# An odd head's turned probabilities: sixteen direct transfers in place of a store and four reads

### Which function is being tuned?

```python
q = einsum('bsh,he->bse', x, w_q).reshape(b, s, GROUPS, HPG, KVC)   # 4 groups x 4 heads of 128
k, v = split(einsum('bsh,he->bse', x, w_kv))                        # one k and v for each group
scores = where(causal, einsum('bqgpd,bkgd->bgqpk', q, k) * SCALE, -inf)
probs = softmax(scores)
ctx = einsum('bgqpk,bkgd->bqgpd', probs, v).reshape(b, s, HEADS * KVC)
x = layernorm(x + einsum('bse,eh->bsh', ctx, w_dense))              # x: 4 x 512 x 512
x = layernorm(x + ffn(x))                                           # 512 -> 2048 -> 512
```

### Which lines change?

Heads go in pairs of an even and an odd one. The even head keeps the way over memory. The odd head's sixteen blocks (32 partitions x 320 elements) go from `turned` straight to `pt_lo`, one transfer each: ten from SyncE's queue and six from ScalarE's at the start of the following head (all sixteen from SyncE's for the last head). VectorE writes an even head into `turned` once all sixteen of the odd head before have landed. ScalarE's cast of the even head of a pair moves ahead of the casts of the weight pieces.

```diff
-TURNS = 4
+TURNS = (4, 16)
+FROM_SP = 10
...
+        SQUARES = [(a, kb) for kb in range(4) for a in range(4)]
+        def square(a, kb):
+            return (pt_lo[32 * kb:32 * kb + 32, 1, a * PER_A:(a + 1) * PER_A].bitcast(F32),
+                    turned[32 * a:32 * a + 32, kb * PER_A:(kb + 1) * PER_A])
...
-        aside = nc.dram_tensor("aside", (2, P, PW), F32).ap()
+        aside = nc.dram_tensor("aside", (P, PW), F32).ap()
...
-            def send(head, pairs, par):
-                sp.wait_ge(turn_landed[par], 16 * TURNS * (pairs + 1))
+            def send(head, pairs):
+                sp.wait_ge(turn_landed[0], 16 * TURNS[0] * (pairs + 1))
                 sp.sem_inc(sp_passed, 1)
                 sp.wait_ge(turn_done, head + 1)
-                sp.dma_start(aside[par], turned[:]).then_inc(turn_sent[par], 16)
+                sp.dma_start(aside, turned[:]).then_inc(turn_sent, 16)
...
+            def straight(head):
+                sp.wait_ge(ctx_ready, START + head - 1)
+                sp.sem_inc(sp_passed, 1)
+                sp.wait_ge(turn_done, head + 1)
+                for a, kb in SQUARES[:FROM_SP if head < G * N - 1 else TURNS[1]]:
+                    to, of = square(a, kb)
+                    sp.dma_start(to, of).then_inc(turn_landed[1], 16)
...
                     if n % 2:
-                        read_back(head - 1, head // 2, 0)
-                    send(head, head // 2, n % 2)
+                        read_back(head - 1, head // 2)
+                        straight(head)
+                    else:
+                        send(head, head // 2)
                     for p in soon[head]:
                         keep_v(p)
-                    if n % 2:
-                        read_back(head, head // 2, 1)
...
+                    if n % 2 == 0 and g * N + n:
+                        act.wait_ge(ctx_ready, START + g * N + n - 2)
+                        act.wait_ge(turn_done, g * N + n)
+                        for a, kb in SQUARES[FROM_SP:]:
+                            to, of = square(a, kb)
+                            act.dma_start(to, of).then_inc(turn_landed[1], 16)
                     for p in late[g * N + n]:
                         turn_high(p)
...
+                    if n % 2 == 0 and g * N + n:
+                        pt_high((g * N + n) // 2 - 1, 0)
                     pieces_high(g, n)
...
                     if n % 2 == 0 and g * N + n:
-                        pt_high((g * N + n) // 2 - 1, 0)
                         pt_high((g * N + n) // 2 - 1, 1)
...
-                    if head:
-                        dve.wait_ge(turn_sent[1 - par], 16 * ((head - 1) // 2 + 1))
+                    if n % 2:
+                        dve.wait_ge(turn_sent, 16 * (head // 2 + 1))
+                    elif head:
+                        dve.wait_ge(turn_landed[1], 16 * TURNS[1] * (head // 2 + 1))
                     turn(head, par, 0)
```

More of the change, by code:

```diff
@@ L317, in layer @@
         resid_loaded = [[sem(f"resid_loaded{b}{t}") for t in range(QT)] for b in range(B)]
-        turn_sent = [sem(f"turn_sent{p}") for p in range(2)]
+        turn_sent = sem("turn_sent")
         turn_landed = [sem(f"turn_landed{p}") for p in range(2)]
@@ L505, in _ @@
             for par in range(2):
-                sp.sem_inc(turn_landed[par], 16 * TURNS)
+                sp.sem_inc(turn_landed[par], 16 * TURNS[par])
             for piece in first[:1] + x_pieces[:KT] + first[1:2] + v_pieces[2:] + v_pieces[:2] + first[2:4]:
@@ L531, in fetch_v, with read_back @@
                              v_aside[b][:, :, t, g * P:(g + 1) * P]).then_inc(v_landed, 16)
-            def send(head, pairs, par):
-                sp.wait_ge(turn_landed[par], 16 * TURNS * (pairs + 1))
+            def send(head, pairs):
+                sp.wait_ge(turn_landed[0], 16 * TURNS[0] * (pairs + 1))
                 sp.sem_inc(sp_passed, 1)
                 sp.wait_ge(turn_done, head + 1)
-                sp.dma_start(aside[par], turned[:]).then_inc(turn_sent[par], 16)
-            def read_back(head, pairs, par):
-                sp.wait_ge(ctx_ready, START + head // 2 * 2)
+                sp.dma_start(aside, turned[:]).then_inc(turn_sent, 16)
+            def read_back(head, pairs):
+                sp.wait_ge(ctx_ready, START + head)
                 sp.sem_inc(sp_passed, 1)
-                sp.wait_ge(turn_sent[par], 16 * (pairs + 1))
+                sp.wait_ge(turn_sent, 16 * (pairs + 1))
                 for kb in range(4):
                     sp.dma_start(
-                        in_quarters(pt_lo[32 * kb:32 * kb + 32, par, :], 0, PER_A).bitcast(F32),
-                        aside[par].rearrange("(a s) (kb c) -> kb s a c", a=4, kb=4)[kb]).then_inc(turn_landed[par], 16)
+                        in_quarters(pt_lo[32 * kb:32 * kb + 32, 0, :], 0, PER_A).bitcast(F32),
+                        aside.rearrange("(a s) (kb c) -> kb s a c", a=4, kb=4)[kb]).then_inc(turn_landed[0], 16)
+            def straight(head):
[5 more added lines that the diff above has]
+                    sp.dma_start(to, of).then_inc(turn_landed[1], 16)
             def load_ffn(m, at):
@@ L941, in pt_high @@
             def pt_high(pairs, par):
-                act.wait_ge(turn_landed[par], 16 * TURNS * (pairs + 2))
+                act.wait_ge(turn_landed[par], 16 * TURNS[par] * (pairs + 2))
                 for lo, hi in HALVES:
```

### What does the profiler show before the change?

One profiled execution on the slowest core, in us unless ns is written; L12 is line 12 of the kernel. 1 busy time (PEld: TensorE's weight loads), 2 busy tenths in 40 slices (PEclk: granted clock), 3 DMA queues, 4 the chain that ended last, 5 costly groups with the idle time before them and its releaser, 6 DMA issues.

```text
span 1048.1 us, 15023 instructions
## 1 busy us (share of the span) xinstructions
PE 1024.0 (98%) x4774; PEld 852.2 (81%) x4774; DVE 814.9 (78%) x2217; ACT 512.4 (49%) x1234; POOL 477.2 (46%) x370
## 2 busy tenths in 40 slices
PE   9999999999999999999999999889999999999997
PEld 7888888877888888887888888778888888888885
DVE  6688677787898988898898999865576697478776
ACT  6565446455565655564654564443423442332443
POOL 5246223434343434343344453351279674657632
PEclk9999999999999999999999999999999999999999
DMA  7977676676666665766564555511021012011013
GB/s 261 294 251 218 207 231 206 207 230 192 191 190 182 180 213 170 195 198 181 146 217 145 152 165 148 166 45 41 1 64 58 1 41 61 20 32 50 11 41 121
DMA packets 95807, 149.89 MB, mean 143 GB/s; under 512 B 9200, under 2 KB 60400, under 8 KB 95728
## 3 DMA queue, kind: packets, MB, share of 16 engines
q1 hardware_dynamic: 88816, 136.35, 43.1%
q10 hardware_dynamic: 6912, 12.59, 4.2%
HBM read 94.37 MB, written 54.53 MB: 142 GB/s over the span
## 4 chain that ended last, share of the span: by engine, by line
PE 72%; DVE 12%; DMA 6%; issue 3%; SPq 2%; POOL 2%; ACT 2%; POOLq 0%; DVEq 0%; ACTq 0%
PE ps L1589 53%; PE ps L1803 10%; PE ps L1623 7%; DMA aside<-turned 2%; DVE probs L1294 2%; DVE turned L1305 2%; SPq L546 2%; DMA resid_late<-in_x 1%; DVE qt_lo L1153 1%; DVE negmax L1332 1%; ACT probs L1050 1%; DMA vals<-v_aside 1%; DMA fraw<-in_w_gate 1%; DVE probs L1327 1%; POOL raw L704 1%
## 5 line engine op out<-in xcount | busy, mean ns | idle before, releaser
L680 POOL TENSOR_TENSOR pt_lo<-pt_lo,pt_hi 128x512 fp32r<-128x512 f32 (+1 forms) x128 | 200.3, 1594 | 335.8 <-ACT pt_hi L945 335.6
L1050 ACT ACTIVATE probs<-probs,negmax 128x128 f32<-128x128 f32 (+3 forms) x256 | 141.9, 556 | 172.3 <-DVE negmax L1332 172.0
L1589 PE MATMUL ps<-xt_hi,wa_hi 128*128 128x512 f32 x352 | 138.3, 393 | 2.7 <-DVE raw L1278 2.7
L1589 PE MATMUL ps<-xt_lo,wa_hi 128*128 128x512 f32 x352 | 138.4, 393 | 0.0
L1589 PE MATMUL ps<-xt_hi,wa_lo 128*128 128x512 f32 x352 | 137.7, 391 | 0.0
L1305 DVE STREAM_TRANSPOSE turned<-probs 128x256 f32<-128x256 f32 (+1 forms) x384 | 133.3, 377 | 2.9 <-DMA aside<-turned 0.4
L1294 DVE TENSOR_SCALAR probs<-probs,rinv 128x128 f32<-128x128 f32 (+3 forms) x256 | 123.9, 506 | 0.0
L704 POOL TENSOR_SCALAR raw<-fraw,nthr 128x512 f32<-128x512 f32 x48 | 85.2, 1780 | 60.2 <-issue 32.2
L945 ACT CAST pt_hi<-pt_lo 128x512 fp32r<-128x512 f32 (+1 forms) x128 | 86.5, 725 | 52.9 <-DMA pt_lo<-aside 52.9
L1327 DVE CUSTOM_DVE_ANT_0 probs<-ps,mask 128x256 f32<-128x256 f32 (+2 forms) x192 | 102.4, 550 | 1.9 <-issue 0.9
L1589 PE MATMUL ps<-wd_hi,mid_hi 128*128 128x512 f32 x256 | 100.3, 392 | 2.3 <-DVE resid_late L1181 2.3
(11 more groups left out here) (244 smaller groups left out, 2339.9 us busy)
## 6 DMA issues: line engine op xcount, KB each, us to landing
aside<-turned SPq DMA_DIRECT2D x64, 640.0 KB, 4.1
pt_lo<-aside SPq DMA_DIRECT2D x256, 160.0 KB, 3.3
v_aside<-stage SPq DMA_DIRECT2D x16, 512.0 KB, 5.2
vals<-v_aside SPq DMA_DIRECT2D x64, 128.0 KB, 4.1
resid<-in_x_t SPq DMA_DIRECT2D x16, 256.0 KB, 4.9
raw<-in_w_q SPq DMA_DIRECT2D x16, 256.0 KB, 4.8
fraw<-in_w_up ACTq DMA_DIRECT2D x16, 256.0 KB, 3.5
raw<-in_w_dense SPq DMA_DIRECT2D x16, 256.0 KB, 4.8
```

The source lines that it names most:

```text
L680: nc.gpsimd.tensor_tensor(to, to.bitcast(F32), in_quarters(pt_hi[:, par, :], lo, hi).bitcast(F32), ALU.subtract).then_inc(pt_split, 1)
L1050: nc.scalar.activation(t, t, ACT.Exp, bias=negmax[:, n % 2, i:i + 1], scale=SCALE, accum_out=rowsum[:, n % 2, i:i + 1]).then_inc(exp_done, 1)
L1589: last = mm(bank_ap, w, v, start=n == 0, stop=n == len(terms) - 1)
```

### How fast was the old version?

| | us |
|---|---|
| median of 3 runs | 1051.34 (1051.07 to 1052.15) |
| profiled execution | 1049.92 |
| its span | 1048.1 |
| TensorE busy in the span | 1024.0 (98%) |
| VectorE busy | 814.9 (78%) |
| ScalarE busy | 512.4 (49%) |
| GpSimd busy | 477.2 (46%) |

### What happened to the run time?

Slower: a run takes 4.7% more time than it did.

| | before | after |
|---|---|---|
| median, us | 1051.67 (4 runs) | 1100.30 (4 runs, 1097.19 to 1106.51) |
| profiled execution, us | 1049.92 | 1101.69 |
| its span, us | 1048.1 | 1099.9 |
| TensorE busy, us | 1024.0 | 1039.7 |
| VectorE busy, us | 814.9 | 808.3 |

The ratio is 1.047, with a 95% interval of 1.0422 to 1.0518: 48.6 us slower. In the profiled executions the span grew by 51.8 us. TensorE's time outside of busy grew from 24.1 to 60.2 us (span less busy), so 36.1 us of that is idle; the other 15.7 us are busy time of the same 4774 matmuls.

The account below looks back on a forecast made before the run. TensorE was taken to bound the stage; 2.5 to 3 us gained through VectorE being earlier, against 0 to 1 us for the held buffer, gave about 2.5 us less, 1048.8 us, range 1043.5 to 1054.0 us.

Parts of the forecast that it names:

- The cost of an issue: On SyncE's queue, ten small transfers at 0.30 to 0.43 us an issue were to cost 3.0 to 4.3 us.
- The landing: After the issues of an odd head's small transfers, landing was to take about 2.4 us.
- The release of the buffer: Turned probabilities' one buffer, held until all sixteen landed: free at 341.7 to 343.0, VectorE wanting it at 341.88; charged 0.5 us in one odd head of eight.
- The case against: Small transfers landing in 3.3 us free the buffer 1 to 2 us late in most heads: 1060 us worst, 1055 likelier; slower 0.25.
- What a wait of VectorE costs: VectorE's wait for the buffer: 0 to 1 us in all after absorption; at worst a third of it reaches TensorE.
- The six issues on ScalarE: ScalarE's six issues, an estimated 2 us, were to lie in an idle stretch before the exponentials.
- Fetches behind the transfers: Fetches and residual loads queued behind the small transfers were to start about 2 us earlier.
- The gain from the earlier cast: GpSimd's subtractions some 0.6 us earlier, 0.6 us off a VectorE stall; over four or five of nine waits, 2.5 to 3 us.

### Why was the prediction wrong?

The forecast was 1048.8 us, 2.5 us less; the kernel took 1100.3 us, 48.6 us more. The main cause: the sixteen small transfers are issued one after the other at about 0.63 us each (ten in 6.23 us), the one buffer of turned probabilities is held until the last has landed, and VectorE waits for it 2.0 us on average in each of 31 even heads, 61.6 us in all. With a second buffer for 18 of the 32 odd heads, and the transfers unchanged, the waits fell to 27.6 us and the time to 1068.5 us; the same saving in all 31 heads would be 55 us (an estimate from that run), the whole of the loss. With half as many transfers of twice the size, they fell to 5.0 us and the time to 1045.0 us. With all sixteen on one queue they rose to 164.9 us and the time to 1173.0 us (one run).

- **The cost of an issue: mis-sized, the step that failed.** The prediction took 0.30 to 0.43 us an issue from the four reads of an odd head, so 3.0 to 4.3 us for ten. They took 6.23 us, as one takes 592 ns. It carried over the fastest and the median figure of another kind of transfer, from memory. The trace of before held two warnings: the 640 KB store took less issue time (0.34 us) than a read of a quarter of its size (0.43 us), so bytes alone did not set it, and the 64 value fetches of 128 KB took 0.61 us each. In the run with transfers of twice the size an issue took 597 ns.
- **The landing was right.** It was put at 2.4 us; the row says 2.1 us for those from SyncE.
- **The release of the buffer was followed correctly but the sum was not.** The prediction named this hold as what stood against it and expected the buffer free 5.4 to 6.7 us after the odd head is ready, with VectorE wanting it 5.6 us after. In one head of the trace after, it came free 7.8 us after (308.22 to about 316.06), with VectorE ready at about 6.4 us.
- **The case against was named by its effect, but for another reason and too cheaply.** It had the buffer 1 to 2 us late in most of 32 heads if the small transfers took 3.3 us to land. They landed in 2.1 us, and the buffer was still 2.0 us late in 31 heads, because of the issues. Its price does not follow from its own figures: 2 us in 32 heads, with a third reaching TensorE, is 21 us and so about 1070 us, not 1060 us at worst; and the 1055 us that it called likelier lay above the stated range, which ended at 1054.0 us.
- **What a wait of VectorE costs was too small, the second term that failed.** A third of it was to reach TensorE in the worst case, and 0 to 1 us in all in the likely one. A third of the measured 61.6 us would be 20.5 us; the kernel lost 48.6 us. With the second buffer 34.0 us less of wait took 31.8 us off, and with eight transfers, which also halve ScalarE's issues, 56.6 us less took 55.3 us off: nearly all of it. VectorE had been busy for some 86 us of 100 from 300 to 500 us, so there was little slack to take it up (argued, not tested). TensorE's share of the chain of work that ended last fell from 72% to 42% of the span: after the change that chain ran in large part past TensorE, which the prediction had bounding the stage. Where the wait was made far longer, with all sixteen on SyncE's queue, a smaller part counted (72.7 of 103.3 us), but there ScalarE was freed of its issues too.
- **Idle TensorE was paid for again in its clock.** Of the 51.8 us of span, 36.1 us are TensorE not busy and 15.7 us are the same matmuls taking longer: from 262 to 268 us, right after TensorE had stood still for 2.56 us, the granted clock was 0.50, the level of 1.2 GHz and not 2.4, and the mean of the span went from 0.997 to 0.985. The prediction had no term for it.
- **The six issues on ScalarE: the 2 us were 3.98 us.** They outlast the idle stretch and put the exponentials about 0.8 us late in that same head. The run with the second buffer kept these issues and still gave back 31.8 us, so they are not the main cause; their own share was not isolated.
- **Fetches behind the transfers came later, not some 2 us earlier.** In that head the next value fetch was issued 6.3 us after the odd head was ready, where it had been 4.8 us, and TensorE's wait for the values grew from 1.5 to 8.6 us. With the second buffer, and the transfers still ahead of the fetches, it was 4.3 us. This is part of the loss; its share was not isolated.
- **The gain from the earlier cast was not there to be seen.** The 0.6 us a stall was to be worth 2.5 to 3 us; with the cast put back the kernel took 1098.8 us beside 1100.3 us, no difference that can be told. A gain of that size would lie inside the intervals of these two, about 5 and 3 us each way, so it is not shown to be absent; but VectorE's divides, which were to lose the stalls, took 125.6 us in all against 123.9 us before.
- **A term that was missed at the end.** For the last head all sixteen issues stand ahead of a weight load on SyncE's queue: they took 10.07 us, and TensorE's wait there grew from 2.7 to 5.6 us. With eight transfers it was 0.7 us.
- **There was a gain to be had.** Eight direct transfers, of the same bytes, in place of store and reads gave 0.9941 (0.9927 to 0.9956) of the time before. That run misplaces the blocks, so it shows what the move costs in time and is no kernel to use; where its 6.5 us come from was not followed.

The Trainium skill, in "DMA: Bandwidth & Descriptors", section "Rules for kernel authors", advises one transfer over all 128 partitions in place of two on halves, as both use the same engines anyway, and says that spreading transfers over issuing engines "only saves sequencer issue time". The traces here go the same way on both: half as many transfers of the same bytes, each over twice the partitions, were 55 us faster, and moving six of sixteen to ScalarE's queue shortened SyncE's issue from 10.09 to 6.23 us. That the halves use the same engines no run here shows.

What stays open: why an issue of a direct transfer takes 0.59 us where the store takes 0.34 and the reads 0.43 us. That it reads on-chip memory is not needed for it, as the value fetches from memory take 0.61 us. No run changed only the side that a transfer reads from, or only its shape.

### What carries over to other kernels?

Count transfers as well as bytes: when a train of small ones holds a buffer, price it as transfers on the longest queue times the measured issue of that kind, up to the start of the last one, plus one landing, and compare it with the moment at which the next writer comes. Take an issue time from a transfer of the same kind, and where none is in the trace, let the range reach the slowest kind that is: here the 0.61 us of the value fetches would have given 6.1 us for ten, against 6.23 us measured. When an engine that is busy for 80 to 90% feeds TensorE in every step, as here, charge a new wait of it in full, and then something for the clock.

### What was not expected of the hardware?

A transfer of 40 KB took longer to issue (592 ns) than one of 640 KB (343 ns), one of 80 KB took 597 ns, and a value fetch of 128 KB from memory 610 ns. Both queues issued at this pace side by side, 612 ns on ScalarE's and 592 ns on SyncE's; with all on SyncE's the median stayed at 591 ns. So what was seen is a cost for each transfer on its own queue, which did not go with the bytes.

Six times in the trace after, from 260 us to 740 us, the granted clock of TensorE fell below 1.00 for a few microseconds, and each time it fell towards the end of a stall of TensorE (2.46 to 5.60 us) or shortly behind it.
